# The table of the expert list, made by one-hot products in PSUM or by indirect scatters to DRAM

## What was changed

The table is computed on the chip. For each of the 64 groups of 128 pairs VectorE makes two one-hot operands: `one_p` (128x128), with a one where a pair's slot row is, and `one_b` (128x475), five parts of 95 blocks, with the pair's number in two digits and its weight as the sum of three bf16 numbers where its block is. TensorE multiplies them and adds all 64 products up in one PSUM bank, four products ahead of each half unit of units 6 to 13. VectorE then puts the number and the weight together (`slotid`, `slotw`). The fill, the 64 scatters and the read back are gone.

```diff
@@ -158,7 +155,15 @@
     r_big = sb("r_big", [128, 1024], F32, RB + 16256)
     r_big2 = sb("r_big2", [128, 1024], F32, RB + 20352)
     r_i = sb("r_i", [128, 192], I32, RB + 24448)
-    assert 24448 + 768 <= 32768
+    r_lh = sb("r_lh", [128, 128], F32, RB + 25216)
+    r_v5 = sb("r_v5", [128, 5 * 64], F32, RB + 25728)
+    r_w = sb("r_w", [128, 192], F32, RB + 27008)
+    r_wb = sb("r_wb", [128, 64], BF16, RB + 27776)
+    r_tab = sb("r_tab", [128, 5 * NB], F32, RB + 27904)
+    assert 27904 + 20 * NB <= 32768
+    NTB = 8
+    one_p = [sb(f"one_p{i}", [128, 128], BF16, CE + 256 * i) for i in range(NTB)]
+    one_b = [sb(f"one_b{i}", [128, 5 * NB], BF16, CE + 2048 + 960 * i) for i in range(NTB)]
 
     HB = [AX0 + 32768, CE, CE + 32768, AX0, CE + 65536]
     w1h = [sb(f"w1h{c}", [128, 8192], BF16, HB[c]) for c in range(NCH)]
...
@@ -522,12 +525,26 @@
                                start=(j == 0), stop=(j == NQT - 1))
             ins.then_inc(full["4"], 1)
 
+        def table(n0, n1):
+            if n0 == 0:
+                take("4", ("tab",))
+            for n in range(n0, n1):
+                t.wait_ge(s_one, 2 * n + 2)
+                ins = t.matmul(bank("4")[:, 0:5 * NB], one_p[n % NTB][:, :],
+                               one_b[n % NTB][:, :], start=(n == 0), stop=(n == 63))
+                if n < 63:
+                    ins.then_inc(s_oneu, 1)
+                else:
+                    ins.then_inc(full["4"], 1)
+
         for g in range(NUP):
             if g == 1:
                 positions()
             t.wait_ge(s_up[g % 4], 16 * (g // 4 + 1))
             for wi in range(2):
                 b = "0123"[(2 * g + wi) % 4]
+                if 6 <= g < 14:
+                    table(4 * (2 * g + wi - 12), 4 * (2 * g + wi - 12) + 4)
                 take(b, ("up", g, wi))
                 for c in range(DC):
                     ins = t.matmul(bank(b), ups[g % 4][:, c * 128:(c + 1) * 128],
...
@@ -905,7 +921,8 @@
         step(v.tensor_scalar(s0, r_v8[:, :], 1.0, None, ALU.subtract))
         step(v.tensor_single_scalar(s1, s0, 127, ALU.bitwise_and))
         step(v.tensor_single_scalar(s2, s0, 7, ALU.arith_shift_right))
-        step(v.scalar_tensor_tensor(addr[:, :], s1, float(NB), s2, ALU.mult, ALU.add))
+        step(v.tensor_copy(r_lh[:, 0:64], s1))
+        step(v.tensor_copy(r_lh[:, 64:128], s2))
 
         def tke(ap):
             return ap.rearrange("p (t k e) -> p t k e", t=4, k=8)
...
@@ -920,16 +937,46 @@
             step(v.tensor_tensor(tke(big), tke(big),
                                  te(cw)[:, h32].unsqueeze(2).to_broadcast([128, 4, 8, NE]),
                                  ALU.mult))
-            step(v.reduce_sum(msrc_f[:, 64 * i:64 * i + 64].rearrange("p (x c) -> p c x", c=2)
-                              [:, 1], big.rearrange("p (x e) -> p x e", e=NE),
-                              axis=AX.X))
-        v.tensor_copy(msrc_i[:, :].rearrange("p (x c) -> p x c", c=2)[:, :, 0:1],
-                      tok8.unsqueeze(2)).then_inc(s_msrc, 1)
-        v.wait_ge(s_msrc, 1)
+            step(v.reduce_sum(r_w[:, 32 * i:32 * i + 32],
+                              big.rearrange("p (x e) -> p x e", e=NE), axis=AX.X))
+        v5 = r_v5[:, :].rearrange("p (x c) -> p x c", c=5)
+        step(v.tensor_copy(v5[:, :, 0:2],
+                           cst[:, C_HILO:C_HILO + 128].rearrange("p (x c) -> p x c", c=2)))
+        for i in range(3):
+            w = r_w[:, 64 * i:64 * i + 64]
+            step(v.tensor_copy(r_wb[:, :], w))
+            step(v.tensor_copy(v5[:, :, 2 + i:3 + i], r_wb[:, :].unsqueeze(2)))
+            if i < 2:
+                step(v.tensor_tensor(r_w[:, 64 * i + 64:64 * i + 128].unsqueeze(2),
+                                     w.unsqueeze(2), v5[:, :, 2 + i:3 + i], ALU.subtract))
+        for n in range(64):
+            if n >= NTB:
+                v.wait_ge(s_oneu, n - NTB + 1)
+            v.tensor_single_scalar(one_p[n % NTB][:, :], cst[:, C_IO:C_IO + 128],
+                                   r_lh[:, n:n + 1], ALU.is_equal).then_inc(s_one, 1)
+            v.scalar_tensor_tensor(
+                one_b[n % NTB][:, :].rearrange("p (c b) -> p c b", c=5),
+                kk[:, 0:NB].unsqueeze(1).to_broadcast([128, 5, NB]),
+                r_lh[:, 64 + n:65 + n],
+                r_v5[:, 5 * n:5 * n + 5].unsqueeze(2).to_broadcast([128, 5, NB]),
+                ALU.is_equal, ALU.mult).then_inc(s_one, 1)
+        b = produced(v, ("tab",))
+        v.tensor_copy(r_tab[:, :], bank(b)[:, 0:5 * NB]).then_inc(done[b], 1)
+        read_out(v, ("tab",))
+
+        def part(i):
+            return r_tab[:, NB * i:NB * i + NB]
+
+        step(v.scalar_tensor_tensor(part(0), part(0), 64.0, part(1), ALU.mult, ALU.add))
+        step(v.tensor_single_scalar(part(1), part(1), 0.5, ALU.is_le))
+        step(v.scalar_tensor_tensor(part(0), part(1), float(NOTOKEN + 1), part(0),
+                                    ALU.mult, ALU.add))
+        step(v.tensor_scalar(slotid[:, 0:NB], part(0), 1.0, None, ALU.subtract))
+        step(v.tensor_tensor(part(2), part(2), part(3), ALU.add))
+        step(v.tensor_tensor(slotw[:, 0:NB], part(2), part(4), ALU.add))
 
     def vector_prog(v):
         v.memset(col[:, 6:7], 1e-5).then_inc(s_const, 1)
-        v.memset(nometa[:, :], NOTOKEN).then_inc(s_const, 1)
         v.memset(pbf[0][:, 272:384], 0.0).then_inc(s_const, 1)
         v.memset(pbf[1][:, 272:384], 0.0).then_inc(s_const, 1)
         for m in range(LC):
...
@@ -1007,9 +1054,8 @@
         routing(v)
         for i in range(3):
             v.memset(xg[i][:, :], 0.0).then_inc(s_xgz, 1)
-        v.wait_ge(s_meta, 16)
-        v.tensor_single_scalar(rowi[:, 0:NB], meta_i[:, :].rearrange("p (k c) -> p c k", c=2)
-                               [:, 0], 3, ALU.arith_shift_right).then_inc(s_rowi, 1)
+        v.tensor_single_scalar(rowi[:, 0:NB], slotid[:, 0:NB], 3,
+                               ALU.arith_shift_right).then_inc(s_rowi, 1)
         produced(v, ("up", NUP - 1, 1))
         for i in range(3, NXG):
             v.memset(xg[i][:, :], 0.0).then_inc(s_xgz, 1)
...
@@ -1063,7 +1109,7 @@
         if o >= NYB:
             v.wait_ge(s_ys[o % NYB], 16 * (o // NYB))
         v.tensor_single_scalar(ysb[o % NYB][:, :], pairof(b)[:, :],
-                               meta_f[:, 2 * k + 1:2 * k + 2], ALU.mult
+                               slotw[:, k:k + 1], ALU.mult
                                ).then_inc(done[b], 1)
 
     def gpsimd_prog(g):
...
@@ -1098,10 +1144,6 @@
                 if gr >= 2:
                     produced(g, ("v", gr - 2, 9))
                 g.dma_start(wvg[gr % 2][:, :], d_wv[gr]).then_inc(s_wv[gr % 2], 16)
-            if h == 1:
-                g.wait_ge(s_const, 4)
-                g.dma_start(d_meta.rearrange("(p x) c -> p (x c)", p=128), nometa[:, :]
-                            ).then_inc(s_nometa, 16)
             if h >= 2:
                 w = h - 2
                 g.dma_start(wo[:, w * 2048:(w + 1) * 2048], d_wo[w]).then_inc(s_wo, 16)
...
@@ -1143,12 +1183,6 @@
                 in_offset=bass.IndirectOffsetOnAxis(ap=widx[:, k:k + 1], axis=0),
                 bounds_check=last_w, oob_is_err=False).then_inc(s_w2[c], 16)
 
-        def send(x):
-            g.indirect_dma_start(
-                out=d_meta, out_offset=bass.IndirectOffsetOnAxis(ap=addr[:, x:x + 1], axis=0),
-                in_=msrc_i[:, 2 * x:2 * x + 2], in_offset=None,
-                bounds_check=last_slot, oob_is_err=False).then_inc(s_send, 16)
-
         def rows(o):
             k, c, s = block_of(o)
             g.indirect_dma_start(
...
@@ -1160,7 +1194,7 @@
             k, c, s = block_of(o)
             read_out(g, ("y", o))
             g.indirect_dma_start(
-                out=d_y8, out_offset=bass.IndirectOffsetOnAxis(ap=meta_i[:, 2 * k:2 * k + 1],
+                out=d_y8, out_offset=bass.IndirectOffsetOnAxis(ap=slotid[:, k:k + 1],
                                                               axis=0),
                 in_=ysb[o % NYB][:, :], in_offset=None,
                 bounds_check=last_y, oob_is_err=False).then_inc(s_ys[o % NYB], 16)
...
@@ -1173,14 +1207,9 @@
             g.dma_start(ups[u % 4][:, :], d_up[u]).then_inc(s_up[u % 4], 16)
             if u >= 4:
                 precast(2)
-            if u == 18:
-                g.wait_ge(s_msrc, 1)
-                g.wait_ge(s_nometa, 16)
-            if 18 <= u < 26:
-                for x in range(8 * (u - 18), 8 * (u - 18) + 8):
-                    send(x)
             if u == 20:
                 g.wait_ge(s_widx, 1)
+                read_out(g, ("tab",))
                 g.wait_ge(s_pc, 16 * NPC)
                 load_w1(1)
             if u == 22:
...
@@ -1190,6 +1219,7 @@
             if u == 26:
                 load_w2(2)
             if u == 28:
+                g.wait_ge(s_rowi, 1)
                 load_w1(0)
             if u == 29:
                 load_w2(0)
...
@@ -1266,10 +1296,6 @@
```

(39 more changed lines are left out.)

## The computation

```python
_, topi = jax.lax.top_k(masked, TOP_K)                 # 8 of 32 experts
wsel = jnp.take_along_axis(scores, topi, axis=1)
wsel = wsel / wsel.sum(-1, keepdims=True) * ROUTED_SCALE
cw = jnp.zeros((T, E), jnp.float32).at[jnp.arange(T)[:, None], topi].add(wsel)
x_lat = x @ fc1_w.T
h = relu2(jnp.einsum('tl,eil->eti', x_lat, w1))
h = h * cw.T[:, :, None]
y_lat = jnp.einsum('eti,eli->tl', h, w2)
routed = y_lat @ fc2_w.T
shared = relu2(x @ shared_up_w.T) @ shared_down_w.T
return (shared + routed).reshape(orig_shape)
```

## Baseline

| what | value |
|---|---|
| timed runs | 2415.41, 2440.24, 2341.55 us (median 2415.41) |
| profiled execution, its own time | 2356.33 us |
| its span on the slowest core (core 3) | 2354.8 us |
| spans of the eight cores | 2260.8 to 2354.8 us |
| matmuls of the up stage (L533), first and last start | 712.2 and 1070.7 us |
| scatters (L1147), first and last start | 873.1 and 987.0 us, x64, 979 ns each on GpSimd |
| read back of the table (L1271) | issued at 1038.1 us, 18.4 us to landing |
| busy: TensorE, VectorE, ScalarE, GpSimd | 80%, 33%, 20%, 28% |

### Profiler output for the unedited kernel

How to read it: one execution, slowest core, us unless ns; L and a number is a source line. 1 busy time by engine, 2 the same in 40 slices (tenths; PEclk the granted TensorE clock), 3 DMA queues, 4 the chain that set the end, 5 groups by cost and what they waited for, 6 DMA issues and landing times.

```text
span 2354.8 us, 36766 instructions; the slowest of 8 cores (2260.8 to 2354.8 us)
## 1 busy us (share of the span) xinstructions
PE 1880.3 (80%) x13976; PEld 1078.4 (46%) x13976; DVE 766.1 (33%) x1283; ACT 479.7 (20%) x951; POOL 657.1 (28%) x749
## 2 busy tenths in 40 slices
PE   5979787957598595587889889888878989829988
PEld 2444343434343142135556566566646666304434
DVE  0466466422224000001222222232212322066648
ACT  0444343100112121122212222222212221000001
POOL 2011110000001015513445555555545552000000
PEclk9999898978799797798999999999979999959999
DMA  9799999999848964699468699988978897979973
GB/s 159 101 132 127 134 127 149 135 159 146 147 102 112 135 125 94 115 219 212 98 185 202 152 233 225 224 197 185 207 171 207 195 232 200 269 210 229 232 146 144
DMA packets 120170, 398.81 MB, mean 169 GB/s; under 512 B 44440, under 2 KB 47016, under 8 KB 105280
## 3 DMA queue, kind: packets, MB, share of 16 engines
q0 software_dynamic: 87792, 309.21, 72.1%
q1 hardware_dynamic: 32208, 87.24, 11.7%
HBM read 972.63 MB, written 127.56 MB: 467 GB/s over the span
## 4 chain that ended last, share of the span: by engine, by line
PE 61%; DMA 20%; issue 9%; another core or an unknown queue 5%; DVE 4%; ACT 1%; POOL 1%; DVEq 0%; SPq 0%; ACTq 0%; POOLq 0%
PE P L556 15%; PE P L571 14%; PE P L533 9%; DMA x<-xr 6%; PE P L597 5%; PE P L356 3%; PE P L489 2%; PE P L628 2%; PE P L543 2%; DMA w2h<-w,widx 2%; DMA x0b<-xkv 2%; DMA ups<-up 2%; DMA wvg<-wv 2%; PE P L449 2%
## 5 line engine op out<-in xcount | busy, mean ns | idle before, releaser
L556 PE MATMUL P<-xT,w1h 128*128 128x128 bf16 x6080 | 393.0, 222 | 105.1 <-issue 98.1
L556 PEld LDWEIGHTS P<-xT,w1h 128*128 128x128 bf16 x6080 | 359.1, 99 | 150.5 <-issue 131.3
L571 PE MATMUL P<-w2h,hT 128*128 128x512 bf16 x1520 | 374.6, 403 | 10.7 <-DMA w2h<-w,widx 9.7
L533 PE MATMUL P<-x1b,ups 128*128 128x512 bf16 x1024 | 252.4, 406 | 106.0 <-DMA ups<-up 55.8
L597 PE MATMUL P<-dnp,interb 128*128 128x512 bf16 x1024 | 225.9, 384 | 58.5 <-DVE acc L1045 54.7
L1022 DVE TENSOR_TENSOR hT<-rt 128x512 bf16<-128x512 f32 x190 | 128.7, 691 | 439.8 <-ACT rt L765 423.9
L765 ACT ACTIVATE rt<-P 128x512 f32<-128x512 f32 x190 | 111.0, 597 | 702.1 <-remote 444.0
L571 PEld LDWEIGHTS P<-w2h,hT 128*128 128x128 bf16 x1520 | 152.5, 103 | 192.6 <-issue 53.2
L533 PEld LDWEIGHTS P<-x1b,ups 128*128 128x128 bf16 x1024 | 104.3, 103 | 253.4 <-issue 150.3
L1065 DVE TENSOR_SCALAR ysb<-P,meta_i 128x1024 f32<-128x1024 f32 x95 | 122.0, 1284 | 228.5 <-PE P L571 157.6
L597 PEld LDWEIGHTS P<-dnp,interb 128*128 128x128 bf16 x1024 | 100.9, 99 | 183.6 <-issue 66.3
(11 more groups left out here) (159 smaller groups left out, 1783.2 us busy)
## 6 DMA issues: line engine op xcount, KB each, us to landing
w1b<-w1a POOLq DMA_DIRECT2D x64, 768.0 KB, 31.1
ys<-y SPq DMA_DIRECT2D x16, 2048.0 KB, 15.3
ups<-up POOLq DMA_DIRECT2D x32, 512.0 KB
dnp<-dn POOLq DMA_DIRECT2D x32, 512.0 KB, 13.1
wqh<-wq POOLq DMA_DIRECT2D x16, 512.0 KB, 15.4
wo<-wo POOLq DMA_DIRECT2D x16, 512.0 KB, 19.2
xr<-xres SPq DMA_DIRECT2D x8, 1024.0 KB, 26.3
x<-xr SPq DMA_DIRECT2D x8, 1024.0 KB, 30.7
```

The source lines that it names most:

```text
L533: ins = t.matmul(bank(b), ups[g % 4][:, c * 128:(c + 1) * 128], x1b[:, c * 1024 + wi * 512:c * 1024 + wi * 512 + 512], start=(c == 0), sto ...
L556: ins = t.matmul(bank(b)[:, (mi % 4) * 128:(mi % 4) * 128 + 128], w1h[c][:, lc * 1024 + mi * 128:lc * 1024 + mi * 128 + 128], xT[o % 2][:, ...
L571: ins = t.matmul(pairof(b)[:, wi * 512:wi * 512 + 512], hT[o % 2][:, ic * 128:(ic + 1) * 128], w2h[c][:, ic * 1024 + wi * 512:ic * 1024 + ...
```

## Forecast, written ahead of the run

The up stage was taken as bound first by the DMA engines, then by something else during the scatters. 2350 us less 30 for the scatters plus 5 for added work gave 2325 us, range 2285 to 2400.

## On the chip

Run time went down by 1.1%.

| | before | after |
|---|---|---|
| median of 21 runs (lowest to highest) | 2344.54 us (2326.55 to 2440.24) | 2332.56 us (2297.20 to 2451.29) |
| ratio, 95% interval | | 0.9885 (0.9848 to 0.9923) |
| profiled execution, its own time | 2356.33 us | 2297.20 us |
| span of core 3 / core 7 | 2354.8 / 2291.1 us | 2278.4 / 2295.3 us |

Executions in which some cores ran at a clearly lower clock are in the medians but not in the ratio, which rests on the others, whose averages are 2338 us before and 2313 us after. The kernel became about 1.15% faster: 27 us of 2344.54.

A forecast was written before the change was run, and what follows sets the result against it.

The forecast's parts named there:

- the stretch of the scatters: Up stage, 873 to 987 us on the profiled core: TensorE busy 53 of 80 us, DMA share 0.53 and 0.63.
- 40 us for core 3: Claimed gain on the profiled core from removing the scatters, since transfers of 880 to 1000 us fill 64 us.
- the added work: 64 VectorE pairs, 58 us, from near 755 us, and 14 us of TensorE matmuls mostly inside weight waits; charged 5 us.
- a sum of 25: Whole kernel: 30 us gained on the slowest core against 5 us charged, taking 2350 us to 2325 us.
- The bound that kept the gain below 67 us: Up stage, 880 to 1000 us: 244 matmuls, worth 53 us undisturbed, so at most 67 us come back.
- The starting point of 2350 us: Whole kernel before the change, set beside the profiled 2356.33 us and the shortest timed 2341.55 us.
- The shares of 0.71 to 0.88: DMA shares of the other cores from 880 to 1000 us, with 324 to 362 matmuls and 20 to 35 us gain.
- stops named issue: TensorE's idle time in the up stage during the scatters, 50.0 us in 35 pieces, beside 55.8 us waiting for `ups`.
- tiny packets: The scatters' small DMA packets in the up stage, listed among what the change removes; no size given.
- The way to the other side: Up stage: TensorE waits for VectorE's one-hot pairs, delaying units and `ups` loads; about 2400 us, slower by over 2% 0.08.

## Looking back

### Why the prediction was right, and which of its steps missed

**The main cause: GpSimd's time ahead of the next weight request.** GpSimd issues both the scatters and the requests for the up stage's weights, in order. Eight scatters and a request took it 10.6 us, TensorE's unit took 6.9. On core 5, with the expert weights that GpSimd requests in between, the eight units took 91.6 us from request to request, and 55.3 us after the change: 36 us less, of which 31 show in the stretch from the first up matmul to the first expert matmul. That stretch fell from 354.9 to 321.5 us in the middle of the eight cores. With the scatters alone put back into the changed kernel it took 351.5 us. With GpSimd kept busy by fills of a tile instead, without any transfer and for 106.2 us, it took 355.5 us. That run, on another chip than the one with the scatters, shows that GpSimd's time is enough for such a loss; at the same rate the scatters' 36 us would cost some 24 (an estimate). The Trainium skill, DMA: Bandwidth & Descriptors, section SWDGE vs HWDGE vs iDMA, says that a GpSimd core computes the descriptor bytes of its DMAs in software. What this case shows fits: each scatter held GpSimd 979 ns, the same when all its rows were dropped.

**Where the gain was looked for: right.** The prediction pointed at the stretch of the scatters, where neither TensorE (53 of 80 us busy) nor the DMA engines (share 0.53 and 0.63) were full. After the change the same 80 us have 316 matmuls for 195.

**Its size: near in sum, short in its parts.** From the scatters it expected 40 us for core 3, 20 to 35 for the others and 30 for the slowest, and charged 5 for the added work. Measured in the stretch, with the added work already paid: 50.1 us on core 3, 28.7 to 36.6 on the others; in the total a ratio of 0.9885 (0.9848 to 0.9923), 27 us, against a sum of 25. So the gain was put too low in the up stage (33 us net in the middle, where 25 was the sum), and the total shows less of it than the stretch does: that 27 lies so near 25 is in part luck. The bound that kept the gain below 67 us held: the weight loads fill the DMA engines from 900 us on (share 1.02 and 1.03), so TensorE can't use all the time that GpSimd gives back. The starting point of 2350 us was some 12 above the 2338 us of before, and the forecast of 2325 is 12 above the 2313 us of after; that it lies close to the median of 2332.56 is luck. The shares of 0.71 to 0.88 that it gave for the other cores reach 0.90, on core 7, which changes nothing.

**What in the scatters costs: missed.** The prediction spoke of TensorE's stops named issue (50.0 us on core 3) and of tiny packets, and not of the time that the scatters take GpSimd. The stops aren't needed for the loss. Before the change the cores 4 to 7 had almost none during the scatters (0.2 us at most), waited 32 to 40 us for weights instead, and gained 28.7 to 31.1 us. With fills instead of scatters the stops vanished and the loss stayed. But where the stops occur they seem to add to it. The cores 0 to 3, with 17.4, 28.9, 40.8 and 50.0 us of them, gained 31.7, 34.5, 36.6 and 50.1 us, and on core 3, the slowest of the profiled execution, GpSimd itself waited 32.7 us for TensorE in between. With the scatters put back, on the same chip as a run with the read back alone, the four cores without stops took 20 to 27 us more than there, the four with stops 30 to 42; with all rows dropped 8 to 30 and 35 to 53. These are single executions, and no run had the stops without the scatters, so what the stops cost by themselves, and what causes them, stays open. Packets cost too where the DMA engines are full: with the same 64 scatters spread, three per unit, so that GpSimd kept up on average, the stretch was still 338.1 us against 321.5; from 900 to 940 us, where the DMA share was about 1.0, it moved 173 GB/s, and 206 with none of the scatters. Another part of its loss lay where they were not full and stays open.

**The read back: costs nothing, as the sum assumed.** It was on the chain of waits before (read, then row numbers, then the first gather), yet with a read back alone in the changed kernel the stretch was 320.4 us. The gathers waited for it, 27.8 us on core 3, and still the first expert matmul came 7 to 11 us after the last up matmul, beside 6 to 11 us without it.

**The added work: 5 us charged, about 7 shown.** VectorE's pair takes 0.71 and 0.28 us, where 0.65 and 0.25 were estimated, from about 754 us on. Making the table twice lengthened the stretch by 7 us. TensorE waits for weights in this part, so half of the 14 us of products hides; why not all of it was not tried. With this cost the parts do not add up: a net gain of 33 us and 7 us for the table make 40, where the scatters put back cost 30 (middle of the cores). The 10 us between stay open; each stretch comes from one execution, and with the scatters put back its cores lie 26 us apart.

**The way to the other side hardly occurred.** The slower case had TensorE waiting for VectorE's pairs. It was VectorE that waited, 54.3 us on core 3, for its buffers to come free; TensorE waited for a pair for 6.2 us on core 5 and 2.5 us at most elsewhere.

### What to carry to other kernels

A queue that requests the next weights must not be given other work that takes longer than one unit of the engine it feeds: compare the time between two requests with the time of a unit, here 10.6 us against 6.9. Small indirect DMAs were paid first on the engine that issues them (979 ns each), though they move almost nothing, so the change to look for is one that takes them off that engine or spreads them, and spread ones still cost 17 us here, in part as bandwidth where the DMA engines were full (173 GB/s instead of 206). A wait that stands on the chain (the read back) isn't worth its length if another arrives at the same time; putting it back alone shows its price.

### What the runs showed of the hardware that was not expected

- An indirect scatter with all 128 addresses beyond the bound took GpSimd the same 979 ns and left the same 32 packets in the record as one that wrote its rows (87792 packets in all in both kernels, 85744 with none of the 64).
- TensorE's matmuls came one at a time, with pauses of up to 3.9 us, while GpSimd issued scatters, without any wait in the profile: on the cores 0 to 3 in the kernel before, 17.4 to 50.0 us from 870 to 1000 us. With the scatters put back, in another execution, it was the cores 4 to 7 that showed it (14.8 to 31.2 us, one pause of 6.3) and the cores 0 to 3 that did not. It vanished when GpSimd was as busy with fills instead of scatters, and when the scatters came three per unit instead of eight. What decides which cores show it stays open.
